# A transformer block whose attention stage writes the residual sum and its statistics, and whose second score pass reads one array

**Profiler page.** How to read it: one execution, slowest core, us unless ns; L and a number is a source line. 1 busy time by engine, 2 the same in 40 slices (tenths; PEclk the granted TensorE clock), 3 DMA queues, 4 the chain that set the end, 5 groups by cost and what they waited for, 6 DMA issues and landing times. The chain is left out here.

```text
span 4373.6 us, 59760 instructions
## 1 busy us (share of the span) xinstructions
PE 3589.1 (82%) x20178; PEld 1423.8 (33%) x20178; DVE 3267.7 (75%) x4504; ACT 3208.9 (73%) x6587; POOL 2938.5 (67%) x1094
## 2 busy tenths in 40 slices
PE   0167685599999999999999999999999999900376
PEld 0133463233333333333333333333333333300243
DVE  9644575788888888888888888888888888368544
ACT  5044474498898998998998898998988988723143
POOL 0011000399999999999999999999999999952211
PEclk9998898699999999999999999999999999955588
DMA  8200699689999999999999999999999998877100
GB/s 280 89 3 5 212 395 341 130 180 192 208 199 205 206 199 205 198 209 203 200 208 195 207 198 205 206 199 207 197 208 204 201 205 186 169 249 249 39 5 5
DMA packets 335171, 809.45 MB, mean 185 GB/s; under 512 B 27084, under 2 KB 210912, under 8 KB 271136
## 3 DMA queue, kind: packets, MB, share of 16 engines
q0 software_dynamic: 66432, 475.04, 53.9%
q1 hardware_dynamic: 222496, 284.46, 22.2%
q10 hardware_dynamic: 45952, 46.27, 3.0%
HBM read 198.90 MB, written 136.48 MB: 77 GB/s over the span
## 5 line engine op out<-in xcount | busy, mean ns | idle before, releaser
L1682 ACT ACTIVATE at_probs<-at_ps_s 128x512 f32<-128x512 f32 x4096 | 2262.1, 615 | 254.7 <-PE at_ps_s L1792 247.3
L1541 POOL TENSOR_TENSOR at_pool_sum<-at_pool_sum,at_probs 128x2048 f32<-128x2048 f32 x448 | 2173.0, 4850 | 30.9 <-DMA at_probs<-at_probs 23.5
L1571 DVE TENSOR_REDUCE at_part_max<-at_ps_max 128x3 f32<-128x1536 f32 x1024 | 1801.3, 1759 | 426.8 <-PE at_ps_max L1715 426.7
L1792 PE MATMUL at_ps_s<-at_qs,at_ks 97*128 97x512 f32 (+1 forms) x4096 | 1523.4, 451 | 6.2 <-ACT at_probs L1682 4.9
L1761 PE MATMUL at_ps_acc<-at_probs,at_v 128*32 128x512 f32 x8192 | 1091.8, 605 | 0.9 <-ACT at_probs L1682 0.9
L1792 PEld LDWEIGHTS at_ps_s<-at_qs,at_ks 97*128 97x128 f32 (+1 forms) x4096 | 626.1, 188 | 1102.4 <-ACT at_probs L1682 815.9
L1573 DVE TENSOR_REDUCE at_part_max<-at_max_copy 128x1 f32<-128x512 f32 x1024 | 692.1, 676 | 0.0
L1634 ACT COPY at_max_copy<-at_ps_max 128x512 f32<-128x512 f32 x1024 | 610.1, 596 | 102.2 <-PE at_ps_max L1715 102.1
L1715 PE MATMUL at_ps_max<-at_ks,at_qs 32*128 32x512 f32 x4096 | 525.4, 500 | 83.0 <-DMA at_ks<-qk_parts 49.3
L1520 POOL DMA_DIRECT2D at_probs<-at_probs x448 | 399.3, 891 | 284.5 <-ACT at_probs L1682 236.7
L1715 PEld LDWEIGHTS at_ps_max<-at_ks,at_qs 32*128 32x128 f32 x4096 | 197.8, 183 | 442.1 <-issue 386.0
(11 more groups left out here) (193 smaller groups left out, 2550.0 us busy)
## 6 DMA issues: line engine op xcount, KB each, us to landing
at_probs<-at_probs POOLq DMA_DIRECT2D x448, 1024.0 KB, 8.3
qk_parts<-pr_hi SPq DMA_DIRECT2D x32, 1024.0 KB, 12.0
qk_parts<-pr_lo SPq DMA_DIRECT2D x32, 1024.0 KB, 12.5
at_qs<-qk_parts SPq DMA_DIRECT2D x320, 64.0 KB, 5.8
at_ks<-qk_parts SPq DMA_DIRECT2D x80, 256.0 KB
s_x<-in_x SPq DMA_DIRECT2D x16, 1024.0 KB
after_ffn<-s_y ACTq DMA_DIRECT2D x16, 1024.0 KB, 6.8
v_tokens<-pr_v SPq DMA_DIRECT2D x32, 512.0 KB, 11.0
```

The costliest lines, as they stand in the source:

```text
L1541: nc.gpsimd.tensor_tensor(acc, first, probs[:, slot(unit, c)], ALU.add).then_inc(pool_added, 1)
L1571: nc.vector.reduce_max(part_max[:, 0:HG - 1, t, c], ps_max[:, 0:HG - 1], AX.X).then_inc(three_max_done, 1)
L1682: nc.scalar.activation(probs[:, slot(unit, c), h], ps_s[:, BANK[unit, j]], ACT.Exp, scale=SCALE).then_inc(exp_done, 1)
L1792: nc.tensor.matmul(ps_s[:, BANK[unit, j]], ks[rows, g, h, c * P:(c + 1) * P], qs[rows, unit % NQB, h, :], start=True, stop=True).then_inc( ...
```

**Old kernel.**

| | before |
|---|---|
| median of three runs | 4374.64 us |
| the profiled execution's own time | 4375.15 us |
| its span in the profile | 4373.6 us |
| busy, TensorE products | 3589.1 us (82%) |
| busy, VectorE | 3267.7 us (75%) |
| busy, ScalarE | 3208.9 us (73%) |
| busy, GpSimd | 2938.5 us (67%) |
| moved by DMA | 809.45 MB, 185 GB/s on average |

**Computes.**

```python
x = x + 0.5 * ffn(layernorm(x), w_router, W_qkv, W_out, g1, g2, W1, W2, W3)
x = x + attn(layernorm(x), Uq, Vq, bq, Uk, Vk, bk, Uv, Vv, bv)       # 8 heads of 32, softmax over 2048 keys
x = x + 0.5 * ffn(layernorm(x), w_router, W_qkv, W_out, g1, g2, W1, W2, W3)

def ffn(x, ...):
    scores = x @ w_router
    _, idx = top_k(scores, 128)
    x_sel = x[idx]                       # attention among the 128 rows, then a gated MLP: x_proc
    return x.at[idx].set(x_proc)
```

**Patch.** Attention also loads the residual rows of its unit (512 rows, 128 columns) and adds them to its output on GpSimd; what it stores is the sum. VectorE takes the statistics of each half row of that sum while it is in SBUF, and keeps them there for the next stage. The second score pass has a new function: it works out all affine factors from the kept statistics at its start, loads the rows of the one stored array into a tile that holds all eight batches, takes the products, and turns the rows into output rows in that tile. The output rows of six batches are stored in this pass, those of the last two during token picking. The routed layer gathers from the one array and adds nothing. In attention the room for the residual rows and the statistics comes from a buffer less for the chunks of exponentials: eight, and each chunk takes the one that is released first by a table of cycles.

```diff
--- before.py
+++ after.py
...
             nc.tensor.transpose(pt[:], sall[:].rearrange("p b t -> p (b t)"), ident[:]).then_inc(transposed, 1)
+class Rows:
+    LATE = 2
+    def __init__(self, nc, tag, ctx, y):
+        self.y = y
+        self.tile = ctx.enter_context(nc.sbuf_tensor(f"{tag}_tile", [P, B, T, D], F32))
+        self.affine = ctx.enter_context(nc.sbuf_tensor(f"{tag}_affine", [P, 2, B, T], F32))
+    def turn(self, nc, b, t):
+        return nc.scalar.activation(self.tile[:, b, t, :], self.tile[:, b, t, :], ACT.Identity,
+                                    scale=self.affine[:, 0, b, t:t + 1], bias=self.affine[:, 1, b, t:t + 1])
+    def store(self, queue, b, half):
+        first = b * S + half * S // 2
+        tiles = slice(half * T // 2, (half + 1) * T // 2)
+        return queue.dma_start(self.y[first:first + S // 2, :].rearrange("(t p) d -> p t d", p=P),
+                               self.tile[:, b, tiles])
+def score_rows(nc, tag, h, stats, w_router, rows, scores):
+    with ExitStack() as ctx:
...
+        @block.sync
+        def _(sp):
+            sp.dma_start(w[:], w_router.partition_broadcast(P)).then_inc(w_in, 16)
+            for b in range(B):
+                sp.dma_start(rows.tile[:, b], h[b * S:(b + 1) * S, :].rearrange("(t p) d -> p t d", p=P)
+                             ).then_inc(h_in[b], 16)
...
+        @block.vector
+        def _(dve):
+            own = Chain(dve, own_done)
+            tt = nc.vector.tensor_tensor
+            me, m2e, mo, m2o = (stats[:, :, :, :, m].rearrange("p b g t -> p (b g t)") for m in (1, 2, 4, 5))
+            both = [half[:, n].rearrange("p b g t -> p (b g t)") for n in range(4)]
+            v = [sm[:, n] for n in range(14)]
...
+            dve.wait_ge(w_copied, 1)
+            for b in range(B):
+                dve.wait_ge(h_in[b], 16)
+                for t in range(T):
+                    n = b * T + t
+                    if n >= 4:
+                        dve.wait_ge(products_done, n - 3)
+                    nc.vector.tensor_tensor_reduce(out=junk[:, n % 4, :], in0=pw[:, 0:D], in1=rows.tile[:, b, t, :],
+                                                   scale=1.0, scalar=0.0, op0=ALU.mult, op1=ALU.add,
+                                                   accum_out=v[11][:, b, t:t + 1]).then_inc(products_done, 1)
+            dve.wait_ge(products_done, B * T)
+            own.step(tt(v[12], v[11], v[9], ALU.mult))
+            tt(v[12], v[12], v[13], ALU.subtract).then_inc(scores_done, 1)
+            dve.wait_ge(affine_done, 2)
+        @block.scalar
+        def _(act):
+            act.wait_ge(var_ready, 1)
+            nc.scalar.activation(sm[:, 5 + 1], sm[:, 5], ACT.Sqrt).then_inc(std_ready, 1)
+            act.wait_ge(w_in, 16)
+            nc.scalar.copy(pw[:, 0:D], w[:]).then_inc(w_copied, 1)
+            act.wait_ge(affine_done, 2)
+            for b in range(B - rows.LATE):
+                for part in range(2):
+                    act.wait_ge(products_done, b * T + (part + 1) * T // 2)
+                    for t in range(part * T // 2, (part + 1) * T // 2):
+                        last = rows.turn(nc, b, t)
+                    last.then_inc(y_done, 1)
+                    act.wait_ge(y_done, 2 * b + part + 1)
+                    rows.store(act, b, part).then_inc(y_out, 16)
+            act.wait_ge(transposed, 1)
+            nc.scalar.copy(sT[:], pt[:]).then_inc(sT_done, 1)
+            act.wait_ge(sT_done, 1)
+            act.dma_start(scores, sT[:]).then_inc(s_out, 16)
+            act.wait_ge(s_out, 16)
+            act.wait_ge(y_out, (B - rows.LATE) * 32)
...
         queue.dma_start(vb[:], v_bias.partition_broadcast(P)).then_inc(self.loaded, 16)
-def pick_tokens(nc, tag, scores, picked, weights):
+def pick_tokens(nc, tag, scores, picked, weights, late_rows=None):
...
         is_rank_done = sem("is_rank_done")
         ordered = sem("ordered")
         picked_done = sem("picked_done")
...
+        if late_rows is not None:
+            @block.scalar
+            def _(act):
+                for n in range(2 * late_rows.LATE):
+                    b, part = B - late_rows.LATE + n // 2, n % 2
+                    for t in range(part * T // 2, (part + 1) * T // 2):
+                        last = late_rows.turn(nc, b, t)
+                    last.then_inc(y_done, 1)
+                    act.wait_ge(y_done, n + 1)
+                    late_rows.store(act, b, part).then_inc(y_out, 16)
+                act.wait_ge(y_out, 2 * late_rows.LATE * 16)
         @block.tensor
         def _(pe):
...
     return bank, after
-def attend(nc, tag, qk, v_dram, out):
+READ_BY = (8, 8, 11, 8, 13, 9, 15, 11, 17, 13, 19, 15, 21, 17, 23, 19)
+def chunk_buffers(units, ring):
+    read_by, owner, buffer, before = [(-1, k) for k in range(ring)], {}, {}, {}
+    for unit in range(units):
+        for c in range(NCYC):
+            read_by.sort()
+            _, k = read_by.pop(0)
+            buffer[unit, c], before[unit, c], owner[k] = k, owner.get(k), (unit, c)
+            read_by.append((unit * NCYC + READ_BY[c], k))
+    return buffer, before
+def attend(nc, tag, qk, v_dram, x, stats, out):
     UQ = 512
     NU = S // UQ
...
     Q_LO_ROWS = ((DH, 0, 1), (0, 1, 4))
     K_LO_ROWS = ((2 * DH, 0, 2), (DH, 2, 4))
     LOADS = 8 * 16
-    RING = 9
+    RING = 8
     NQB = 3
     MERGES_OUT = 4
     PER_CYC = TILES // NCYC
...
     ND = len(DMA_PAIRS)
     BANK, AFTER = score_banks(B * BU, TILES, PER_CYC)
+    BUFFER, BEFORE = chunk_buffers(B * BU, RING)
     def slot(unit, c):
-        return (unit * NC + c) % RING
+        return BUFFER[unit, c]
     def adds_through(c):
...
         part_max = sb("part_max", [P, HG, QT, QT])
         neg_max = sb("neg_max", [P, HG * QT])
         max_row = sb("max_row", [HG * QT, P], F32R)
-        ones = sb("ones", [P, P])
+        ones = sb("ones", [P, DH])
         ident = sb("ident", [P, P])
         oT = sb("oT", [P, UQ])
...
+        xt = sb("x", [P, QT, P])
         ps_max = psum("ps_max", [P, HG, 512])
         ps_s = psum("ps_s", [P, RINGS, UQ])
         ps_acc = psum("ps_acc", [P, UQ])
...
+        x_in = sem("x_in")
+        h_done = sem("h_done")
+        stats_done = sem("stats_done")
         o_out = [sem(f"o_out{n}") for n in range(2)]
         block = ctx.enter_context(nc.Block())
...
             def store(unit, b, un):
                 g, u = un // NU, un % NU
-                sp.wait_ge(o_done, unit + 1)
+                sp.wait_ge(h_done, unit + 1)
                 sp.sem_inc(load_turn, 1)
                 sp.dma_start(out[bass.ds(b * S + u * UQ, UQ), g * P:(g + 1) * P].rearrange("(t p) c -> p t c", p=P),
                              o[:, un % 2].rearrange("p t h d -> p t (h d)")).then_inc(o_out[un % 2], 16)
+            def load_x(b, un):
+                g, u = un // NU, un % NU
+                sp.dma_start(xt[:], x[bass.ds(b * S + u * UQ, UQ), g * P:(g + 1) * P].rearrange("(t p) c -> p t c", p=P)
+                             ).then_inc(x_in, 16)
...
+            load_x(0, 0)
             def batch(b, first_batch=False, last=False):
...
                         store(unit - 1, b, un - 1)
                     elif not first_batch:
                         store(unit - 1, b - 1, BU - 1)
+                    if unit > 0:
+                        load_x(b, un)
                     if u < NU - 1 and ahead:
                         load_k(*to_load, K_PIECES[3 * u + 1:3 * u + 2])
                     elif ahead:
...
                     first = acc
                 nc.gpsimd.tensor_tensor(acc, first, probs[:, slot(unit, c)], ALU.add).then_inc(pool_added, 1)
+            def add_x(unit):
+                k = unit % 2
+                pool.wait_ge(x_in, unit * 16 + 16)
+                pool.wait_ge(o_done, unit + 1)
+                h = o[:, k].rearrange("p t h d -> p t (h d)")
+                nc.gpsimd.tensor_tensor(h, h, xt[:], ALU.add).then_inc(h_done, 1)
             for unit in range(B * BU):
                 if unit > 0:
                     add(unit - 1, ADDS - 2)
...
                 for d in range(2, ND):
                     add(unit, d - 2)
                     start_pair(unit, d)
+                    if unit > 0 and d == 2:
+                        add_x(unit - 1)
                 add(unit, ND - 2)
             for n in (ADDS - 2, ADDS - 1):
                 add(B * BU - 1, n)
+            add_x(B * BU - 1)
         @block.vector
...
                 nc.vector.reciprocal(rz[:], ps_close(unit).rearrange("p (t h d) -> p t h d", t=QT, h=HG)[:, :, :, 0]
                                      ).then_inc(rz_done, 1)
+            def stats_of(unit):
+                b, g, u = unit // BU, unit % BU // NU, unit % NU
+                dve.wait_ge(h_done, unit + 1)
+                for t in range(QT):
+                    nc.vector.bn_stats(stats[:, b, g, u * QT + t, :], o[:, unit % 2, t].rearrange("p h d -> p (h d)")
+                                       ).then_inc(stats_done, 1)
```

(112 more changed lines are left out.)

**Forecast.** The prediction took TensorE to be busy nearly throughout attention, DMA to set the second score pass and VectorE the end of token picking. It summed 4375 - 84 - 11 + 15 = 4295 us, between 4268 and 4335.

**Effect.** About level: a run takes 0.3% less time than it did.

The changed kernel took 4360.71 us in the median of 11 runs (4351.24 to 4373.49), against 4374.61 us (4370.07 to 4379.59, 11 runs) for the kernel before beside it. The ratio is 0.997, with a 95% interval of 0.9959 to 0.998: faster by 14 us, not by 80. The profiled execution, at 4351.24 us, is the quickest of the 11; its span is 4349.6 us, 24 us under the span before.

The account below looks back on a forecast made before the run.

Parts of the forecast that it names:

- The gains: Behind attention: 84 us saved in the second score pass and 11 us in the routed layer.
- The score pass: Second score pass: one array less to move cuts 172 us to 88 us, 84 us saved.
- a choice between 80 and 100 us: Second score pass: 16.8 MB in and 12.6 MB out take 100 us at 294 GB/s, 80 us at 370.
- Storing a quarter of the output during token picking: Token picking: a quarter of the output goes out where DMA is nearly idle and VectorE sets the end.
- Gathering from one array: Routed layer: eight gathers fall away ahead of the first statistics, 10 us, plus an add: 11 us saved.
- The tail of attention: End of attention: 2 us more allowed.
- The step that failed: Attention, 64 units: additions, statistics and residual loads mostly hidden, 0.2 us a unit allowed, 13 us.
- allotting the chunk buffers by release: Attention: eight buffers by release give chunks a cycle of slack, nine in turn gave several none; no wait expected.
- the packet estimate: Attention: residual reload adds 32,768 packets of 512 B; at 70 ns a packet over 16 engines, 2.2 us a unit.
- The GpSimd additions and VectorE statistics: Attention: 1.2 us of adding a unit mostly fits 3.8 us of GpSimd idle; statistics fall where VectorE waits.
- The rival: Attention: full DMA, late pair sums, no room; 2.2 us DMA and 1.2 us adding show: 218 us, about 4498; slower 0.06.

**Why the prediction was wrong.**

The forecast was 4295 us, from 84 us saved in the second score pass, 11 us in the routed layer and 15 us paid in attention and at its end. The measured time was 4360.7 us.

**The gains came as forecast.** The score pass was to take 88 us where it took 172. It took 86.2 us against 171.6 in the two profiles, with DMA busy throughout (share 1.00) at 345 GB/s, so 85.4 us were saved. The 88 us was a choice between 80 and 100 us, the times at two rates of DMA, so that it came within 2 us is in part luck. Storing a quarter of the output during token picking cost nothing there (77.2 us against 77.4). Gathering from one array saved 13.8 us. The tail of attention grew by 2.6 us, where 2 were allowed.

**The step that failed was attention: 13 us were allowed, and it took 73.5 us more** (3064.8 us against 2991.3 from first to last exponential, in a profiled execution 9 us quicker than the median). Two things made that up.

The first and largest is the step in which allotting the chunk buffers by release was to give chunks a cycle of slack, so that eight would cause no wait. The change's table counts chunk 15 as read by cycle 19 from the start of its unit, and gives its buffer to chunk 4 of the next unit, in cycle 20; that cycle was not there. (By the same table chunks 7 and 8 have no cycle to spare at all.) From the end of chunk 15's last exponential to the start of chunk 4 it was 11.5 us in the kernel before. The adding DMA that reads chunk 15, a pair sum, landed 12.9 us after that exponential at one unit boundary in four before the change, and 13.7 us after it. So ScalarE stood still for pair sums, 41.2 us in 33 waits that the kernel before did not have; 35.4 us of that was for chunk 15's buffer. With the eight buffers put alone into the kernel before, and nothing else of the change, the kernel went from 4375.0 to 4410.6 us, 36 us slower. In the changed kernel, moving the entry of chunk 15 from 19 to 22, at the same room and the same traffic, brought 4360.7 down to 4315.8 us. That is the main cause: it is worth 36 to 45 us, depending on what else is in the kernel.

The waits alone do not make up that price. Behind many of them TensorE, which had stood idle too (2.30 us at one such place), was granted half its clock (0.50, 1.2 GHz) for 3.4 to 10.2 us. With the eight buffers alone in the kernel before, 8 of the 14 units with a long wait had such a fall and took 51.3 us on average, the other 6 took 48.0 us, and without the change such units take 47.1 us: some 26 of the 39 us that the early buffer cost them lie in that difference, and only about 3 of these 26 are longer waits (1.9 us against 1.6 on average). Two of the 14 units waited 1.49 and 1.50 us; the one without a fall took 47.9 us, the one with it 51.1. With the later entry for chunk 15 one fall of 3.4 us was left in the whole stretch from 860 to 3800 us, against 54.6 us at the lower clock in the changed kernel.

The numbers for the wait lay in the trace of the kernel before: 11.5 us of room against sums that landed after 12.9 us at one boundary in four. The old nine buffers hid these sums, since chunk 15's buffer was next wanted by chunk 8 of the following unit.

The second is the residual load, 2.2 us of DMA time a unit by the packet estimate, of which 0.2 was to show. Loading the residual rows once, and not for each unit, took the changed kernel from 4360.7 to 4326.5 us, and from 4315.8 to 4288.8 us where chunk 15 had its later entry: 27 to 34 us, or 0.4 to 0.5 us a unit. In time it is not spread evenly: with the later entry, taking the loads out brought one unit in four from 48.7 to 47.5 us, and the others from 46.9 to 47.2 down to 46.7. Most of it shows as waits of TensorE for two other transfers of the same load queue, keys and the rows of maxima (the score maxima, written beside the queries). From 860 to 3800 us these waits came to 26.8 us in the changed kernel and 3.8 with the rows loaded once, and with the later entry to 25.8 and 4.1. Whether the loads hold these transfers up by their traffic or by their place in the queue stays open. Issuing keys ahead of the residual load removed TensorE's wait for keys and no time (4317.4 us against 4315.8), though its runs scatter by 28 us.

**What was right about attention.** The GpSimd additions and VectorE statistics were to fit into idle time. With the later entry and the residual rows loaded once, but every addition and statistic made, attention took 2999.3 us from first to last exponential, 8 us more than before the change, so they cost little; how much of the 8 us is theirs was not tried apart. The addition took 1.6 us, not the 1.2 us scaled from the larger one.

**The rival was half right.** It said that pair sums would land late and that eight buffers would leave no room, and that is what happened at one unit boundary in four. But its 218 us were the price of something else, 2.2 us of loads and 1.2 us of additions in every unit. Of the loads 0.4 to 0.5 us a unit showed, and with the loads and the early buffer gone attention was 8 us longer in all, or 0.1 us a unit, additions included.

The sum of chunks 14 and 15 took 9.4 to 9.9 us from issue to landing at three unit boundaries of four before the change and 12.4 us at the fourth. By the issue times in the trace, a 768 KB piece of keys is issued toward the end of just that unit and a 768 KB set of queries at the start of the next; that these loads lengthen the sum was not tried apart. Taking the residual loads out of the changed kernel shortened the sums, from 10.7 to 10.9 us at three boundaries and 13.1 at the fourth to 10.2 and 12.8 us. The Trainium skill's page "DMA: Bandwidth & Descriptors", section "Queues, rings and completion order", says that each engine takes turns, packet by packet, between the queues that have work for it. By that rule a sum is slower while another queue's loads are in flight, and the traces agree so far as the 12.4 us and the sums without residual loads go.

**What to carry to other kernels.**

A rotation of buffers must be sized by the slowest reader at the place where it recurs, not by the median: look up the longest landing, and at which step of the period it falls, before a table of release times is trusted. When a gain behind a long stage is bought with a buffer or a load inside that stage, what the stage pays in each unit, times the number of units, is the price to compare. A wait that leaves TensorE idle can cost more than its own length: look at the granted clock behind it. If only one period in four is longer, compare that period with its neighbors; sums over the stage hide it.

**What the runs showed of the hardware.**

The additions of 128 x 2048 on GpSimd became longer without any change of their own: 4848 ns on average from 860 to 3800 us before, 5015 ns after. The second to fifth after each residual addition account for it, at 5.2 to 5.3 us in place of 4.9, and they were as long with the residual rows loaded once (5.2 to 5.3 us) but not with the eight buffers alone in the kernel before (4.9 us). So it comes with the residual addition or the statistics, not with the residual loads; spans on GpSimd are rough in this profile, and the cause was not looked for.
